# Channel sums on TensorE from the first product on, fewer folds on VectorE, the bias at mode zero and the pointwise part behind the first inverse folds

## The chip, the cores and the metric

The program runs on one core of a Trainium2 chip. A core has TensorE (PE in the rows: matmuls, with weight loads PEld beside them), VectorE (DVE), ScalarE (ACT), GpSimd (POOL) and SyncE (SP, which here issues the DMAs). They run their own instruction streams and meet at semaphores. The metric is the device time of one execution in microseconds (us), as the median of several.

## The reference

Two layers in float32 on an image x of 2 x 64 x 64 x 32. The first is an attention-like layer with three large projections and one output projection; it takes nearly all of the time and the change does not touch it. The second is a Fourier layer, and it is the end of the kernel:

```python
def _L1_conv_ref(x, kernel, conv_w, conv_b):
    x_ft = jnp.fft.rfftn(x, axes=(1, 2))
    x_low = x_ft[:, :kmax, :kmax, :]
    filt_low = jnp.einsum('bijc,coij->bijo', x_low, kernel)
    ...
    x_filt = jnp.fft.irfftn(x_filt_ft, axes=(1, 2))
    x_conv = jnp.einsum('bhwc,co->bhwo', x, conv_w) + conv_b
    return jax.nn.gelu(x_filt + x_conv)

x = x + _L0_conv_ref(_gn(x), ...)
x = x + _L1_conv_ref(_gn(x), L1_conv_kernel, L1_conv_conv_w, L1_conv_conv_b)
```

The low 16 x 16 modes of x are mixed over the 32 input channels by a complex weight per mode (the einsum over c), and a pointwise 32 x 32 product over the channels, with a bias, is added after the inverse transform.

## The kernel before, in words

Up to about 1571 us the kernel streams weight tiles, splits each in a high part (ACT) and a low part (DVE), and runs three matmuls per block on PE (lines 931, 932, 935). After that comes the tail, the Fourier layer. Its order is written out by hand, engine by engine; semaphores in the dictionary `tail` tie the engines together. An instruction that waits holds back everything behind it on its own engine.

The tail in order:

- **Forward modes.** PE multiplies by the grid matrix (`grid`, line 1066), DVE and POOL apply twiddle factors, PE folds them to modes (`fold`, line 1073). The last fold signals `modes`. Meanwhile ACT writes the normalised image `xp` and signals `xp`.
- **Pointwise part, first half.** PE writes the bias into the four output banks with a matmul of one row of ones against the bias row (line 1105, 1 x 512, four times). Then it turns `xp` in four groups of four transposes (`conv_turn`, line 1095) through banks 5 and 6; ACT copies each group to `xg_t` (line 525); PE multiplies each group by the weight `conv_q` into the output bank (`conv`, line 1101, 4 x 4 matmuls).
- **Mixing.** The complex product over 32 channels is done with three real products, `mac1`, `mac2` and `mac3`, each of 4096 columns (32 channels x 128). DVE makes each in two halves of 2048 columns (line 841) and adds the first 16 channels onto the last 16 (`fold_halves`, line 849). PE sums the remaining 16 channels with 16 matmuls against the identity (`channel_sum`, line 1119), 48 in all for the three. One such float32 matmul stands as two records in the trace; a transpose stands as one.
- **Filter.** DVE combines the three sums (lines 862 to 868), PE turns the result (line 1127) and ACT copies it to `filt_t` (line 527).
- **Inverse.** For each of four groups g: `fold_back(g)` on PE (line 1135, 4 matmuls, 8 records, into banks 4 to 7), eight products on DVE (`inverse_products`, line 879), two sums on POOL (lines 342 and 343, not for the last group), `grid_back(g)` on PE (line 1147, two matmuls into output bank g, four for the last group). Only two sets of banks and buffers exist, so `fold_back(g+2)` waits for the DVE products of group g, and `inverse_products(2)` for the POOL sums of group 0.
- **Out.** ACT's gelu (line 531), DVE's residual sum (line 886), and a DMA for each group.

On SP, the constants of the tail are loaded (lines 318 to 320: `end_const` and two small loads for bias and ones) ahead of the four loads of the last weight tile.

Of the kernel before, what the change touches and what calls it, by code (L numbers as in the profile page):

```python
# [18 lines left out]
B, H, W, C = 2, 64, 64, 32  # L19
P = 8  # L20
HEADS, DIM = 8, 32
GH, GW = H // P, W // P
# [3 lines left out]
M = PIX * HEADS  # L26
# [14 lines left out]
SG = 4  # L41
SP16 = PIX // SG
QP = 4
NQ = SP16 // QP
# [59 lines left out]
            np.concatenate(end, 1).astype(np.float32))  # L104


END_WIDTHS = [256, 64, 64, 16, 16, 64, 64, 128, 128, 128, 8, 1, 2048, 128]


def program(nc, x, Wq, Wk, Wv, Wo, bo, modes, conv_b, small_const, start_const, end_const, out):  # L110
    f32, f32r = mybir.dt.float32, mybir.dt.float32r
    ALU, ACT, AX = mybir.AluOpType, mybir.ActivationFunctionType, mybir.AxisListType
    v, s_, t_ = nc.vector, nc.scalar, nc.tensor
    ctx = ExitStack()
    with ctx:
# [21 lines left out]
        store = sb("store", [128, DIM * M])  # L137
# [22 lines left out]
        bank = [banks[:, i, :] for i in range(8)]  # L160
# [5 lines left out]
        ident, batch_mean = (const[:, 3 * PIX + 128 * i:3 * PIX + 128 * i + 128] for i in range(2))  # L166
# [25 lines left out]
        MAC = AB * C * C  # L192
# [10 lines left out]
        (grid_fwd, tw_c, tw_s, fold_re, fold_im, itw_c, itw_s, g_c, g_mc, g_ms,  # L203
         mode_w, constant_mode, fold_inv, conv_q) = ends
        fold_inv = fold_inv.rearrange("p (g r n) -> p g r n", g=SG, r=2)
        bias_q = store[0:1, at:at + SP16 * C]
        ones = store[0:1, at + SP16 * C:at + SP16 * C + 128]
        assert at + SP16 * C + 128 <= DIM * M

        place = [0]  # L210

        def scratch(n):
# [18 lines left out]
        mac1, mac2 = flat[:, 0:MAC], flat[:, MAC:2 * MAC]  # L231
        xg_t = [row_buf, col_buf, q_spec, prod_re]
# [21 lines left out]
        end_in, k_in, k_copied, k_summed = sem("end_in"), sem("k_in"), sem("k_copied"), sem("k_summed")  # L254
        stored = sem("stored")
        tail = {n: sem(f"tail_{n}") for n in (
            "x1", "xp", "weighted", "grid", "tw", "tw_sum", "modes", "xw", "cT", "cTs", "mac",
            "mac_part", "mac_sum", "filt_part", "filt", "fT", "fTs", "e", "eprod", "zsum", "sum", "gelu", "out")}


        GN_STEPS, GN_SUM, GN_VAR = 11, 4, 5
# [1 line left out]
        DVE_VAR = LN_END + 3  # L263
        GN2 = DVE_VAR + 6
        ACT_LN, ACT_LN2 = 2, 3
        END_LOADS = 3
        K_PART = MAC // (DIM - K_AT)
        X_TURN = (1, 2, 3, 4)
        GRID, MODES_BANK, GN_BANK = (4, 5, 6), 7, 0
# [13 lines left out]
        @block.sync  # L283
        def _(sp):
            def load(tile, g, src):

                need(sp, mm_done, subs_before(tile) + 2 * g - 2 * SLOTS + 2)
                slot = UNITS * tile[1] + g
                sp.dma_start(ring[:, slot, :], src).then_inc(arrived[slot], 16)

            def tile_rows(tile, w, d):
                for g in range(4):
                    load(tile, g, w[d, g])

# [24 lines left out]
            sp.dma_start(bias_q, conv_b[:, 0:SP16 * C]).then_inc(end_in, 16)  # L319
            sp.dma_start(ones, conv_b[:, SP16 * C:]).then_inc(end_in, 16)  # L320
            tile_rows(O_LAST, Wo, DIM - 1)

            for g in range(SG):
                sp.wait_ge(tail["out"], g + 1)
                sp.dma_start(out[:, g * SP16 * C:(g + 1) * SP16 * C], out_sb[:, g, :]).then_inc(stored, 16)
            sp.wait_ge(stored, 16 * SG)
# [20 lines left out]
        def _(act):  # L347
# [174 lines left out]
            last.then_inc(tail["xp"], 1)  # L522
            for g in range(SG):
                act.wait_ge(tail["cT"], g + 1)
                s_.activation(xg_t[g][:, :], bank[5 + g % 2][:, :], ACT.Copy).then_inc(tail["cTs"], 1)
            act.wait_ge(tail["fT"], 1)
            s_.activation(filt_t, bank[5][:, 0:256].rearrange("p (h n) -> p h n", h=2), ACT.Copy).then_inc(tail["fTs"], 1)
            for g in range(SG):
# [5 lines left out]
        def _(dve):  # L534
# [171 lines left out]
            last = DIM - 1  # L706
# [134 lines left out]
                    v.tensor_tensor(of_mac(dst)[:, part], of_mac(k)[:, part],  # L841
                                    x_at.to_broadcast([128, C * AB, C])[:, part], ALU.mult).then_inc(ready, 1)

            def fold_halves(dst, pieces, products_before):
                dve.wait_ge(tail["mac_part"], products_before)
                n = MAC // 2 // pieces
                for i in range(pieces):
                    a, b = dst[:, n * i:n * i + n], dst[:, MAC // 2 + n * i:MAC // 2 + n * i + n]
                    v.tensor_tensor(b, b, a, ALU.add).then_inc(tail["mac"], 1)

            products(mac1, k_re, xm[:, :, 0:1], tail["mac_part"])
            fold_halves(mac1, 1, 2)
            products(mac2, k_im, xneg.unsqueeze(2), tail["mac_part"])
            fold_halves(mac2, 1, 4)
            products(mac3, k_sum, xsum.unsqueeze(2), tail["mac_part"])
            fold_halves(mac3, 2, 6)

            by_fold = lambda a: a.rearrange("p (f o) -> p f o", f=AB)
            filt_of = filt.rearrange("p (o f r) -> p f o r", o=C, f=AB)
# [1 line left out]
            dve.wait_ge(tail["mac_sum"], 2)  # L861
            v.tensor_copy(filt_im, s_im).then_inc(tail["filt_part"], 1)
            dve.wait_ge(tail["filt_part"], 1)
            v.tensor_tensor(filt_of[:, :, :, 0], by_fold(s_re), by_fold(filt_im), ALU.add).then_inc(tail["filt"], 1)
            v.tensor_tensor(filt_im, filt_im, s_re, ALU.subtract).then_inc(tail["filt_part"], 1)
            dve.wait_ge(tail["filt_part"], 2)
            dve.wait_ge(tail["mac_sum"], 3)
# [28 lines left out]
        def _(pe):  # L896
# [177 lines left out]
                                         start=(ri == 0), stop=(ri == 1))  # L1074
                return last

            pe.wait_ge(end_in, 16 * END_LOADS)
            lag = 3
            for n in range(8 + lag):
                if n < 8:  # L1080
# [11 lines left out]
            def conv_turn(g):  # L1092
                need(pe, tail["cTs"], g - 1)
                for q in range(NQ):
                    last = t_.transpose(bank[5 + g % 2][:, bass.ts(q, 128)], xp[:, bass.ts(NQ * g + q, 128)], ident)
                last.then_inc(tail["cT"], 1)

            def conv(g):
                pe.wait_ge(tail["cTs"], g + 1)
                for q in range(NQ):  # L1100
                    t_.matmul(bank[g][:, bass.ts(q, 128)], xg_t[g][:, bass.ts(q, 128)], conv_q, start=False, stop=False)

            pe.wait_ge(tail["xp"], 1)
            for g in range(SG):
                t_.matmul(bank[g][:, :], ones, bias_q, start=True, stop=False)  # L1105
            pe.wait_ge(tail["xw"], 1)
            conv_turn(0)
            for g in range(SG):
                if g + 1 < SG:
                    conv_turn(g + 1)  # L1110
                conv(g)

            def channel_sum(dst, mac, pieces, ready):
                first = C // 2
                n = (C - first) // pieces
                for c in range(first, C):
                    if (c - first) % n == 0:
                        pe.wait_ge(tail["mac"], ready + (c - first) // n)
                    last = t_.matmul(bank[dst][:, 0:128], ident, mac[:, bass.ts(c, 128)], start=(c == first), stop=(c == C - 1))  # L1119
                last.then_inc(tail["mac_sum"], 1)  # L1120

            channel_sum(4, mac1, 1, 1)
            channel_sum(6, mac2, 1, 2)
            channel_sum(MODES_BANK, mac3, 2, 3)
            pe.wait_ge(tail["filt"], 2)
            for h in range(2):
                last = t_.transpose(bank[5][:, 128 * h:128 * h + 128], filt[:, 128 * h:128 * h + 128], ident)
# [22 lines left out]
            fold_back(0)  # L1150
            fold_back(1)
            for g in range(SG):
                if g + 2 < SG:
                    fold_back(g + 2)
                grid_back(g)
# [4 lines left out]
        "L1_conv_kernel", "L1_conv_conv_w", "L1_conv_conv_b"]  # L1160


_ON_CHIP = ["x", "L0_conv_Wq", "L0_conv_Wk", "L0_conv_Wv", "L0_conv_Wo", "L0_conv_bo", "L1_conv_kernel", "L1_conv_conv_b",
            "small_const", "start_const", "end_const"]


# [40 lines left out]
```

## Time and profile before

| | us |
|---|---|
| median of 3 runs | 1647.39 (1647.11 to 1648.27) |
| profiled execution, its own time | 1646.47 |
| its span in the trace | 1644.7 |
| PE busy | 1588.9 (97%) |
| DVE busy | 1474.5 (90%) |
| ACT busy | 1240.4 (75%) |

The profiled execution has its own time of 1646.47 us, of which 1.77 us lie around the span. Times of day in the rows are us from the start of the span. The busy shares are means over the whole kernel; the change is in the last 50 us, where they say little.

### The profile page before, as it was taken

Reading aid. Unit: us, or ns where it says so; the run is one execution under the profiler, and the core shown is the slowest. Engines: PE = TensorE matmul, PEld = TensorE weight load, DVE = VectorE, ACT = ScalarE, POOL = GpSimd, SP = SyncE. Lnnn points to the kernel's source line nnn. Section 1 sums busy time; section 2 is a strip of 40 time slices with the busy share of each in tenths; the row PEclk is TensorE's granted clock in tenths of the full one; section 3 lists DMA queues with packets and bytes.
Section 4 is the critical chain, followed back from the end, with each engine's and each line's share of the span. In section 5 each row is a group of like instructions: output and inputs, shape, how many; then the busy total and the mean of one; then the engine's idle time right before and its main releaser. Section 6 shows DMA issues by size and latency. Waiting matters only on the chain.

```text
span 1644.7 us, 22835 instructions
## 1 busy us (share of the span) xinstructions
PE 1588.9 (97%) x7894; PEld 1284.6 (78%) x7894; DVE 1474.5 (90%) x1076; ACT 1240.4 (75%) x950; POOL 18.9 (1%) x26
## 2 busy tenths in 40 slices
PE   2999999999999999999998999999999999999898
PEld 1778778778787787787776888888888888888776
DVE  6898898898898898898988999999999999999867
ACT  4978888878878888888857777777877777887621
POOL 0000000000000000000000000000000000000021
PEclk9999999999999999999998999999999999999979
DMA  6988898898898898898886999999999999999600
GB/s 266 337 344 335 330 345 333 331 349 334 329 346 333 331 346 333 332 352 328 337 332 234 382 379 374 377 376 378 381 375 377 377 382 363 422 391 378 266 1 26
DMA packets 75268, 544.41 MB, mean 331 GB/s; under 512 B 8370, under 2 KB 8627, under 8 KB 9396
## 3 DMA queue, kind: packets, MB, share of 16 engines
q1 hardware_dynamic: 74964, 542.92, 85.8%
q10 hardware_dynamic: 288, 1.28, 0.2%
q8 instruction: 9, 0.15, 0.0%
q14 instruction: 7, 0.06, 0.0%
HBM read 543.12 MB, written 1.05 MB: 331 GB/s over the span
## 4 chain that ended last, share of the span: by engine, by line
PE 93%; DVE 3%; ACT 2%; issue 1%; DMA 1%; POOL 0%; SPq 0%; DVEq 0%; ACTq 0%; POOLq 0%
PE bank L931 28%; PE bank L935 28%; PE bank L932 27%; PE bank L982 2%; PE bank L961 2%; PE bank L953 2%; ACT w_hi L356 1%; PE bank L1022 1%; DVE w_lo L632 1%; PE bank L1073 1%; PE bank L1119 1%; PE bank L1147 1%; DMA store<-in_x 1%; PE bank L1066 1%; PE bank L1105 0%
## 5 line engine op out<-in xcount | busy, mean ns | idle before, releaser
L632 DVE TENSOR_TENSOR w_lo<-arena,w_hi 128x2048 fp32r<-128x2048 f32 x512 | 1152.8, 2286 | 120.3 <-ACT w_hi L356 117.7
L356 ACT ACTIVATE w_hi<-arena 128x2048 fp32r<-128x2048 f32 x512 | 964.8, 1915 | 141.0 <-PE bank L935 134.7
L931 PE MATMUL bank<-w_hi,x_hi 128*128 128x512 f32 x1536 | 609.0, 396 | 1.9 <-DVE x_lo L619 1.9
L935 PE MATMUL bank<-w_hi,x_lo 128*128 128x512 f32 x1536 | 599.0, 390 | 0.8 <-DVE col_k L639 0.8
L932 PE MATMUL bank<-w_lo,x_hi 128*128 128x512 f32 x1536 | 598.8, 390 | 0.0
L931 PEld LDWEIGHTS bank<-w_hi,x_hi 128*128 128x128 f32 x1536 | 288.4, 188 | 73.6 <-DVE w_lo L632 12.4
L935 PEld LDWEIGHTS bank<-w_hi,x_lo 128*128 128x128 f32 x1536 | 288.3, 188 | 63.1 <-DVE col_k L639 1.2
L932 PEld LDWEIGHTS bank<-w_lo,x_hi 128*128 128x128 f32 x1536 | 288.7, 188 | 57.0
L931 PE MATMUL bank<-w_hi,o_hi 128*128 128x512 f32 x512 | 204.4, 399 | 14.5 <-DVE w_lo L632 14.5
L935 PE MATMUL bank<-w_hi,o_lo 128*128 128x512 f32 x512 | 201.2, 393 | 0.0
L932 PE MATMUL bank<-w_lo,o_hi 128*128 128x512 f32 x512 | 200.9, 392 | 0.0
L931 PEld LDWEIGHTS bank<-w_hi,o_hi 128*128 128x128 f32 x512 | 97.2, 190 | 34.9 <-issue 15.7
L935 PEld LDWEIGHTS bank<-w_hi,o_lo 128*128 128x128 f32 x512 | 97.0, 190 | 20.9
L932 PEld LDWEIGHTS bank<-w_lo,o_hi 128*128 128x128 f32 x512 | 97.4, 190 | 19.5
L462 ACT ACTIVATE o_hi<-col_buf 128x512 fp32r<-128x512 f32 x32 | 20.3, 633 | 110.2 <-PE bank L935 109.3
L392 ACT ACTIVATE row_buf<-bank 128x512 f32<-128x512 f32 x64 | 71.4, 1116 | 28.8 <-PE bank L935 27.9
L411 ACT ACTIVATE q_swap<-bank 32x512 f32<-32x512 f32 x128 | 75.6, 591 | 1.5
L451 ACT ACTIVATE row_buf<-bank 128x512 f32<-128x512 f32 x32 | 36.0, 1124 | 17.6 <-PE bank L935 17.6
L953 PE MATMUL bank<-const,row_buf 128*128 128x128 f32 x256 | 38.3, 272 | 0.0
L953 PEld LDWEIGHTS bank<-const,row_buf 128*128 128x128 f32 x256 | 31.6, 139 | 8.3
L456 ACT ACTIVATE q_spec<-prod_re,small 128x512 f32<-128x512 f32 x32 | 25.7, 804 | 7.8 <-DVE prod_re L733 7.8
L745 DVE TENSOR_TENSOR o_lo<-col_buf,o_hi 128x512 fp32r<-128x512 f32 x32 | 22.1, 690 | 7.2 <-ACT o_hi L462 5.6
(139 smaller groups left out, 728.9 us busy)
## 6 DMA issues: line engine op xcount, KB each, us to landing
arena<-in_L_conv_Wq SPq DMA_DIRECT2D x128, 1024.0 KB, 4.8
arena<-in_L_conv_Wk SPq DMA_DIRECT2D x128, 1024.0 KB, 4.8
arena<-in_L_conv_Wv SPq DMA_DIRECT2D x128, 1024.0 KB, 4.8
arena<-in_L_conv_Wo SPq DMA_DIRECT2D x128, 1024.0 KB, 4.8
store<-in_L_conv_kernel SPq DMA_DIRECT2D x1, 2048.0 KB, 14.9
store<-in_end_const SPq DMA_DIRECT2D x1, 1556.5 KB
store<-in_x SPq DMA_DIRECT2D x2, 512.0 KB, 7.1
store<-in_L_conv_bo ACTq DMA_DIRECT2D x1, 1024.0 KB, 9.3
```

Of the source, the lines that this page charges most:

```text
L356: s_.activation(w_hi[:, g, :], ring[:, slot, :], ACT.Copy).then_inc(hi_done, 1)
L392: s_.activation(to_chunks(row_buf), from_tile(acc), ACT.Copy).then_inc(row_ready, 1)
L411: last = s_.activation(halves(q_swap[dst:dst + 32, :]), q_modes[other:other + 32], ACT.Copy)
L451: s_.activation(to_chunks(row_buf), from_tile(acc), ACT.Copy).then_inc(v_row, 1)
L456: s_.activation(q_spec[:, :], prod_re[:, :], ACT.Identity, scale=ln2_row[:, 0, bass.ds(d, 1)], bias=ln2_row[:, 1, bass.ds(d, 1)]).then_inc ...
L632: v.tensor_tensor(w_lo[:, slot, :], ring[:, slot, :], w_hi[:, g, :].bitcast(f32), ALU.subtract).then_inc(lo_done, 1)
L931: t_.matmul(acc, a_hi, hi, start=start, stop=False)
L932: t_.matmul(acc, a_hi, lo, start=False, stop=False)
L935: last = t_.matmul(acc, a_lo, hi, start=False, stop=stop)
L953: last = t_.transpose(bank[COL][:, bass.ts(j, 128)], row_buf[:, bass.ts(j, 128)], ident)
L961: last = t_.matmul(modes[64 * half:64 * half + 64, h, :], fwd[rows], col[rows, bass.ts(half, 256)], start=True, stop=True)
L982: last = t_.matmul(back_y[64 * h:64 * h + 64, half, :], mat[rows], prod[rows, bass.ts(h, 256)], start=first, stop=not first)
```

## The change

The four bias matmuls and their two loads go; the bias is added to the filter at mode zero (`bias_rows`, 32 more columns of `end_const`) by a small DVE instruction. All 16 transposes of `xp` come together, right behind the forward modes, each group into its own output bank (0 to 3). The 16 pointwise matmuls move from there to behind `fold_back(0)` and `fold_back(1)`. Of the channel sums PE now takes all 32 channels of `mac1` (no fold), 24 of `mac2` (one fold of 1024 columns in place of 2048) and, as before, 16 of `mac3` (the fold of 2048 columns in four pieces of 512 in place of two of 1024). PE begins each sum as soon as the half of the product that it reads is there.

```diff
-            sp.dma_start(bias_q, conv_b[:, 0:SP16 * C]).then_inc(end_in, 16)
-            sp.dma_start(ones, conv_b[:, SP16 * C:]).then_inc(end_in, 16)
...
-                s_.activation(xg_t[g][:, :], bank[5 + g % 2][:, :], ACT.Copy).then_inc(tail["cTs"], 1)
+                s_.activation(xg_t[g][:, :], bank[g][:, :], ACT.Copy).then_inc(tail["cTs"], 1)
...
-            def fold_halves(dst, pieces, products_before):
+            def fold_in(dst, n, pieces, products_before):
+
                 dve.wait_ge(tail["mac_part"], products_before)
-                n = MAC // 2 // pieces
+                n //= pieces
                 for i in range(pieces):
                     a, b = dst[:, n * i:n * i + n], dst[:, MAC // 2 + n * i:MAC // 2 + n * i + n]
                     v.tensor_tensor(b, b, a, ALU.add).then_inc(tail["mac"], 1)
 
             products(mac1, k_re, xm[:, :, 0:1], tail["mac_part"])
-            fold_halves(mac1, 1, 2)
             products(mac2, k_im, xneg.unsqueeze(2), tail["mac_part"])
-            fold_halves(mac2, 1, 4)
+            fold_in(mac2, MAC // 4, 1, 4)
             products(mac3, k_sum, xsum.unsqueeze(2), tail["mac_part"])
-            fold_halves(mac3, 2, 6)
+            fold_in(mac3, MAC // 2, 4, 6)
...
-            v.tensor_tensor(filt_of[:, :, :, 0], by_fold(s_re), by_fold(filt_im), ALU.add).then_inc(tail["filt"], 1)
+            v.tensor_tensor(filt_of[:, :, :, 0], by_fold(s_re), by_fold(filt_im), ALU.add).then_inc(tail["filt_re"], 1)
+            dve.wait_ge(tail["filt_re"], 1)
+            v.tensor_tensor(filt_of[:, 0, :, 0], filt_of[:, 0, :, 0], bias_rows, ALU.add).then_inc(tail["filt"], 1)
...
+            def conv_turn(g):
+                for q in range(NQ):
+                    last = t_.transpose(bank[g][:, bass.ts(q, 128)], xp[:, bass.ts(NQ * g + q, 128)], ident)
+                last.then_inc(tail["cT"], 1)
+
-            pe.wait_ge(end_in, 16 * END_LOADS)
+            pe.wait_ge(end_in, 16)
...
-            pe.wait_ge(tail["xp"], 1)
-            for g in range(SG):
-                t_.matmul(bank[g][:, :], ones, bias_q, start=True, stop=False)
-            pe.wait_ge(tail["xw"], 1)
-            conv_turn(0)
-            for g in range(SG):
-                if g + 1 < SG:
-                    conv_turn(g + 1)
-                conv(g)
-
-            def channel_sum(dst, mac, pieces, ready):
...
-            channel_sum(4, mac1, 1, 1)
-            channel_sum(6, mac2, 1, 2)
-            channel_sum(MODES_BANK, mac3, 2, 3)
+            part, folded = tail["mac_part"], tail["mac"]
+            pe.wait_ge(tail["xw"], 1)
+            channel_sum(4, mac1, 0, {0: (part, 1), 16: (part, 2)})
+            channel_sum(6, mac2, 8, {8: (part, 3), 16: (folded, 1)})
+            channel_sum(MODES_BANK, mac3, 16, {16: (folded, 2), 20: (folded, 3), 24: (folded, 4), 28: (folded, 5)})
...
             fold_back(0)
             fold_back(1)
             for g in range(SG):
+                conv(g)
+            for g in range(SG):
                 if g + 2 < SG:
                     fold_back(g + 2)
                 grid_back(g)
```

On PE, from the last forward modes (L1073 before, L1070 after) to the first inverse folds (L1135, L1124), before: L1105 is the bias, L1095 the transposes, L1101 the pointwise matmuls, L1119 the channel sums, L1127 the turn of the filter.

```order
L1073 MATMUL bank<-store,arena 128x16 x16
L1105 MATMUL bank<-store 128x512 x4
L1095 MATMUL bank<-const,arena 128x128 x8
L1101 MATMUL bank<-store,row_buf 128x128 x4
L1095 MATMUL bank<-const,arena 128x128 x4
L1101 MATMUL bank<-store,col_buf 128x128 x4
...
L1119 MATMUL bank<-arena,const 128x128 x48
L1127 MATMUL bank<-const,arena 128x128 x2
L1135 MATMUL bank<-store,arena 128x256 x12
L1147 MATMUL bank<-arena,store 128x512 x2
```

The same stretch of PE in the change, where the transposes are L1076, the channel sums L1106, the pointwise matmuls L1100, the inverse folds L1124 and the inverse grid L1136.

```order
L1070 MATMUL bank<-store,arena 128x16 x16
L1076 MATMUL bank<-const,arena 128x128 x16
L1106 MATMUL bank<-arena,const 128x128 x72
L1116 MATMUL bank<-const,arena 128x128 x2
L1124 MATMUL bank<-store,arena 128x256 x8
L1100 MATMUL bank<-store,row_buf 128x128 x4
L1100 MATMUL bank<-store,col_buf 128x128 x4
L1100 MATMUL bank<-store,q_spec 128x128 x4
L1100 MATMUL bank<-store,prod_re 128x128 x4
L1124 MATMUL bank<-store,arena 128x256 x4
L1136 MATMUL bank<-arena,store 128x512 x2
```

The bias rows are gone, 16 transposes stand alone ahead of 72 sums in place of 48, and the pointwise matmuls stand between the second and the third inverse fold.

On DVE, the mixing and the filter before: L841 are halves of the products, L849 the folds, L862 to L868 the filter, L879 the inverse products.

```order
L841 TENSOR_TENSOR arena<-store,arena 128x2048 x2
L849 TENSOR_TENSOR arena<-arena 128x2048
...
L849 TENSOR_TENSOR arena<-arena 128x1024 x2
L862 COPY arena<-bank 128x128
L864 TENSOR_TENSOR arena<-bank,arena 128x4x32
L865 TENSOR_TENSOR arena<-arena,bank 128x128
L868 TENSOR_TENSOR arena<-bank,arena 128x4x32
L879 TENSOR_TENSOR arena<-bank,store 128x4x64 x32
```

And in the change, where the products are L836, the folds L845, the bias L861.

```order
L836 TENSOR_TENSOR arena<-store,arena 128x2048 x4
L845 TENSOR_TENSOR arena<-arena 128x1024
L836 TENSOR_TENSOR arena<-store,arena 128x2048 x2
L845 TENSOR_TENSOR arena<-arena 128x512 x4
L857 COPY arena<-bank 128x128
L859 TENSOR_TENSOR arena<-bank,arena 128x4x32
L861 TENSOR_TENSOR arena<-arena,store 128x32
L862 TENSOR_TENSOR arena<-arena,bank 128x128
L865 TENSOR_TENSOR arena<-bank,arena 128x4x32
```

The fold behind the first products is gone, the second is half as long, the third comes in four pieces, and one instruction of 32 columns stands in the filter.

## Rows read from the trace of the kernel before

**Rows 1.** The page: the span.
```profile
span 1644.7 us, 22835 instructions
```

**Rows 2.** Chain that ended last, from 1590 us: start, us, engine and line, records.
```profile
1595.32 7.12 PE bank L1105 x8
1602.44 1.90 PE bank L1095 x8
1604.34 1.91 PE bank L1101 x8
1606.24 0.71 PE bank L1095 x4
1606.96 0.89 PE bank L1101 x8
1607.85 0.44 PE bank L1095 x4
1608.29 1.85 PE bank L1101 x16
1610.13 10.73 PE bank L1119 x96
...
1629.72 1.98 PE bank L1147 x4
1631.71 1.73 PE bank L1135 x8
1633.43 7.13 PE bank L1147 x16
```

**Rows 3.** Windows of PE: stretch, its us, busy (records), granted clock, DMA.
```profile
1595.30:1606.00 10.70, 10.70 (x25) 0.50 0.00 0
1606.00:1607.00 1.00, 1.00 (x8) 0.66 0.00 0
1607.00:1620.90 13.90, 13.86 (x124) 1.00 0.00 1
```

**Rows 4.** Timeline of DVE in the mixing: start, busy us, line, shapes.
```profile
1595.88 0.28 DVE L827 SCALAR_TENSOR_TENSOR arena<-stat,store,arena 128x32 f32<-128x32 f32 x1
...
1596.66 4.49 DVE L841 TENSOR_TENSOR arena<-store,arena 128x2048 f32<-128x2048 f32 x2
...
1601.18 2.29 DVE L849 TENSOR_TENSOR arena<-arena 128x2048 f32<-128x2048 f32 x1
...
1614.64 2.36 DVE L849 TENSOR_TENSOR arena<-arena 128x1024 f32<-128x1024 f32 x2
1617.32 0.29 DVE L862 COPY arena<-bank 128x128 f32<-128x128 f32 x1 [0.32 <-PE bank L1119]
...
1620.96 0.39 DVE L868 TENSOR_TENSOR arena<-bank,arena 128x128 f32<-128x128 f32 x1 [2.81 <-PE bank L1119]
```

**Rows 5.** Timeline of the inverse, PE, DVE and POOL: idle before in brackets.
```profile
1622.32 3.73 PE L1135 MATMUL bank<-store,arena 128*128 128x256 f32 x16 [0.47 <-ACT arena L527]
1624.35 8.16 DVE L879 TENSOR_TENSOR arena<-bank,store 128x256 f32<-128x256 f32 x24 [3.00 <-PE bank L1135]
1627.14 2.00 PE L1135 MATMUL bank<-store,arena 128*128 128x256 f32 x8 [1.10 <-DVE arena L879]
...
1628.40 1.27 POOL L343 TENSOR_TENSOR arena<-arena 128x512 f32<-128x512 f32 x1
```

**Rows 6.** Timeline of PE at the kernel's start, where it first has work.
```profile
32.86 3.68 PE L919 MATMUL bank<-const,store 128*128 128x128 f32 x16 [18.27 <-DVE store L614]
37.47 0.50 PE L931 MATMUL bank<-w_hi,x_hi 128*128 128x512 f32 x1 [0.93 <-DVE x_lo L619]
37.80 0.39 PE L932 MATMUL bank<-w_lo,x_hi 128*128 128x512 f32 x1
```

**Rows 7.** Timeline of the last weight tile: PE's first matmul, ACT's fourth copy.
```profile
1558.06 0.76 PE L931 MATMUL bank<-w_hi,o_hi 128*128 128x512 f32 x1 [5.00 <-DVE w_lo L632]
...
1559.89 1.91 ACT L356 ACTIVATE w_hi<-arena 128x2048 fp32r<-128x2048 f32 x1 [0.55 <-DMA arena<-in_L_conv_Wo]
```

More of the change, by code:

```diff
@@ L104, in dft_constants, with program @@
             np.concatenate(end, 1).astype(np.float32))
-END_WIDTHS = [256, 64, 64, 16, 16, 64, 64, 128, 128, 128, 8, 1, 2048, 128]
-def program(nc, x, Wq, Wk, Wv, Wo, bo, modes, conv_b, small_const, start_const, end_const, out):
+END_WIDTHS = [256, 64, 64, 16, 16, 64, 64, 128, 128, 128, 8, 1, 2048, 128, 32]
+def program(nc, x, Wq, Wk, Wv, Wo, bo, modes, small_const, start_const, end_const, out):
     f32, f32r = mybir.dt.float32, mybir.dt.float32r
@@ L203, in program @@
         (grid_fwd, tw_c, tw_s, fold_re, fold_im, itw_c, itw_s, g_c, g_mc, g_ms,
-         mode_w, constant_mode, fold_inv, conv_q) = ends
+         mode_w, constant_mode, fold_inv, conv_q, bias_rows) = ends
         fold_inv = fold_inv.rearrange("p (g r n) -> p g r n", g=SG, r=2)
-        bias_q = store[0:1, at:at + SP16 * C]
-        ones = store[0:1, at + SP16 * C:at + SP16 * C + 128]
-        assert at + SP16 * C + 128 <= DIM * M
+        assert at <= DIM * M
         place = [0]
@@ L257, in program @@
             "x1", "xp", "weighted", "grid", "tw", "tw_sum", "modes", "xw", "cT", "cTs", "mac",
-            "mac_part", "mac_sum", "filt_part", "filt", "fT", "fTs", "e", "eprod", "zsum", "sum", "gelu", "out")}
+            "mac_part", "mac_sum", "filt_re", "filt_part", "filt", "fT", "fTs", "e", "eprod", "zsum", "sum", "gelu", "out")}
         GN_STEPS, GN_SUM, GN_VAR = 11, 4, 5
@@ L265, in program @@
         ACT_LN, ACT_LN2 = 2, 3
-        END_LOADS = 3
         K_PART = MAC // (DIM - K_AT)
@@ L1089, in _ @@
             last.then_inc(tail["modes"], 1)
[L1092 to L1096, printed above, removed]
+            pe.wait_ge(tail["xp"], 1)
+            for g in range(SG):
+                conv_turn(g)
             def conv(g):
@@ L1100, in conv, with channel_sum @@
                 for q in range(NQ):
-                    t_.matmul(bank[g][:, bass.ts(q, 128)], xg_t[g][:, bass.ts(q, 128)], conv_q, start=False, stop=False)
-            pe.wait_ge(tail["xp"], 1)
-            for g in range(SG):
-                t_.matmul(bank[g][:, :], ones, bias_q, start=True, stop=False)
-            pe.wait_ge(tail["xw"], 1)
-            conv_turn(0)
-            for g in range(SG):
-                if g + 1 < SG:
-                    conv_turn(g + 1)
-                conv(g)
-            def channel_sum(dst, mac, pieces, ready):
-                first = C // 2
-                n = (C - first) // pieces
+                    t_.matmul(bank[g][:, bass.ts(q, 128)], xg_t[g][:, bass.ts(q, 128)], conv_q, start=(q == 0), stop=False)
+            def channel_sum(dst, mac, first, waits):
                 for c in range(first, C):
-                    if (c - first) % n == 0:
-                        pe.wait_ge(tail["mac"], ready + (c - first) // n)
+                    if c in waits:
+                        pe.wait_ge(*waits[c])
                     last = t_.matmul(bank[dst][:, 0:128], ident, mac[:, bass.ts(c, 128)], start=(c == first), stop=(c == C - 1))
                 last.then_inc(tail["mac_sum"], 1)
-            channel_sum(4, mac1, 1, 1)
-            channel_sum(6, mac2, 1, 2)
-            channel_sum(MODES_BANK, mac3, 2, 3)
+            part, folded = tail["mac_part"], tail["mac"]
[3 more added lines that the diff above has]
+            channel_sum(MODES_BANK, mac3, 16, {16: (folded, 2), 20: (folded, 3), 24: (folded, 4), 28: (folded, 5)})
             pe.wait_ge(tail["filt"], 2)
@@ L1152, in _ @@
             for g in range(SG):
+                conv(g)
+            for g in range(SG):
                 if g + 2 < SG:
@@ L1160 @@
         "L1_conv_kernel", "L1_conv_conv_w", "L1_conv_conv_b"]
-_ON_CHIP = ["x", "L0_conv_Wq", "L0_conv_Wk", "L0_conv_Wv", "L0_conv_Wo", "L0_conv_bo", "L1_conv_kernel", "L1_conv_conv_b",
+_ON_CHIP = ["x", "L0_conv_Wq", "L0_conv_Wk", "L0_conv_Wv", "L0_conv_Wo", "L0_conv_bo", "L1_conv_kernel",
             "small_const", "start_const", "end_const"]
@@ L1192 @@
         [np.tile(arrays[f"L0_conv_ln2_{n}"], (128, 1)) for n in ("scale", "bias")], 1))
-    conv_b = np.tile(np.repeat(arrays["L1_conv_conv_b"], QP), NQ)
-    arrays["L1_conv_conv_b"] = np.concatenate([conv_b, np.ones(128, np.float32)])[None]
     conv_w = np.zeros((QP, C, C, QP), np.float32)
@@ L1199 @@
     arrays["start_const"], end = dft_constants()
-    arrays["end_const"] = np.ascontiguousarray(np.concatenate([end, conv_w.reshape(128, -1)], 1))
+    bias = np.zeros((128, C), np.float32)
+    bias[0::GH * GW] = arrays["L1_conv_conv_b"]
+    arrays["end_const"] = np.ascontiguousarray(np.concatenate([end, conv_w.reshape(128, -1), bias], 1))
     args = [nc.dram_tensor(f"in_{n}", a.shape, mybir.dt.float32, kind="ExternalInput").ap() for n, a in ((n, arrays[n]) for n in _ON_CHIP)]
```

## The prediction

> **What bounds the kernel now.** I read the page first, for the span against which times of day stand [rows 1]; then the chain of waits from 1590 us on, since the change touches nothing earlier; then the granted clock in the same stretch; then the timelines of DVE and of the inverse.
>
> The chain shows that from 1595.32 to 1620.86 us the end of the kernel hangs on PE alone [rows 2]: eight bias records (7.12), then transposes and pointwise matmuls in turn (1.90 + 1.91 + 0.71 + 0.89 + 0.44 + 1.85 = 7.70), then 96 records of the 48 channel sums (10.73). No wait stands between them. DVE has its first folded product at 1603.47 (the fold that begins at 1601.18) [rows 4], yet the first sum begins at 1610.13: PE is late, not DVE. DVE's last fold ends at 1617.00, and then DVE waits 2.81 for the last sum before it can finish the filter [rows 4].
>
> The second view matters as much: PE ran at the lower of its two clock levels (0.50, 1.2 GHz) to 1606.0, with PE busy all that time; the mean of 0.66 over the next us puts the rise to 2.4 GHz at 1606.68, and it stays there through the sums [rows 3]. So a transpose cost 0.2375 early (1.90 / 8) and 0.11 late (0.44 / 4), a pointwise matmul 0.4775 early (1.91 / 4), and a sum at the full clock 0.2235 (10.73 / 48) [rows 2].
>
> After the sums, the inverse is bound by PE too from 1629.72: 1.98, 1.73 and 7.13 without a gap [rows 2]. Ahead of it PE has room: the first two inverse folds end at 1626.05, the third waits until 1627.14 for DVE and ends at 1629.14, and the first grid matmul waits for POOL until 1629.72 (1628.40 + 1.27 and a hop) [rows 2, 5]. That is 1.09 + 0.58 us of gaps.
>
> **The change, part by part.**
>
> *Ahead of the sums.* The bias goes: 7.12 less. The pointwise matmuls go from here: 1.91 + 0.89 + 1.85 = 4.65 less. The 16 transposes stay, now all at the lower clock: 16 x 0.2375 = 3.80 in place of 3.05. The first sum may begin at 1595.32 + 3.80 = 1599.12, which is 11.01 earlier than 1610.13. Its data are there: the first half product ends at 1596.66 + 4.49 / 2 = 1598.91 [rows 4].
>
> *The sums.* 72 in place of 48: 72 x 0.2235 = 16.09 at the full clock. The open cost is when the clock rises. In the tail it rose 4.24 us after the first transpose (1602.44 to 1606.68), with transposes and pointwise matmuls in between [rows 2, 3]. At the kernel's start 16 transposes ran alone at 0.23 each (3.68 / 16), so at the lower clock to their end; the first matmul after them took 0.50 where the lower clock gives 0.76 [rows 6, 7], and the second 0.39. So the clock was up between 3.7 and 4.9 us after the first transpose. The change has the same 16 transposes. I take 4.24: rise at 1599.56; 0.44 us of sums run at 0.4775, which costs 0.44 / 0.4775 x 0.254 = 0.23. The bounds 3.7 and 4.9 move this by -0.2 and +0.4. End of the sums: 1599.12 + 16.09 + 0.23 = 1615.44, against 1620.86.
>
> The Trainium skill, in "TensorE: Matmul & The Clock Gate", section "Part 4: PE-mode transpose", speaks against this step: it says that transpose-mode work does not count as busy for the clock, so that it does not bring the full rate. The rows of the kernel's start say otherwise, as 16 transposes and nothing else stood ahead of the rise. By the row the sums end at 1615.44; by the rule at 1617.5, the first rival below.
>
> *Is DVE in time?* Four products from 1596.66 end at about 1605.65, the fold of 1024 columns (2.36 / 2 = 1.18) at 1606.83, two more products at 1611.32. A fold of 512 columns is not in the trace: at least a quarter of 2.29 = 0.57, at most 1.18. I take 0.62 (half of 1.18, with a little overhead, as the time goes with the columns: 2.29 and 1.18 for 2048 and 1024). The four pieces are there at 1611.94, 1612.56, 1613.18 and 1613.80; PE wants them at 1611.86, 1612.8, 1613.7 and 1614.5. A wait of 0.08 at most: end at 1615.5, so **5.35** earlier. At 1.18 each the last piece comes at 1616.04, the sums end at 1616.95, and the gain here is 3.9. Then DVE's filter: in the chain of 0.32, 0.39 and 0.28 the bias adds an instruction of 32 columns, between nothing and 0.39 (the dearest here), likely 0.28 as L827 [rows 4]. It ends near 1615.1 and hides behind the last sums, whose end L868 needs anyway; without that cover it would cost its 0.28.
>
> *The pointwise matmuls in the inverse.* 16 x 0.2235 = 3.58 at the full clock go behind the second inverse fold, into 1.67 us of gaps. Count from the start of the first inverse fold (1622.32 before). Pointwise from 3.73 to 7.31; the third fold, whose DVE products are there at 4.8, runs to 9.04; the first grid matmuls (POOL done at 7.35) to 10.75, where they ended at 9.39 before. The fourth fold ends at 12.48, the second grid at 14.2. The third grid needs POOL's last sums: DVE's third group waits for the third fold (9.1) and takes 8.16 / 3 = 2.72, POOL two times 1.27, so 14.4, much like the 0.29 of wait that 7.13 held before over 16 x 0.4275. End at 19.65, before 18.25: **1.4 later**. Bounds: 0, if the gaps swallow all of it, and 1.9 (3.58 - 1.67). Nothing else is queued behind: DVE is free from 15.3, and gelu, residual and the last DMA follow the last grid as before.
>
> *The loads.* Two small loads leave SP's queue ahead of the last weight tile, and 32 columns more are loaded in the large one. ACT's fourth copy waits 0.55 for its DMA, so at most 0.55 could be won; but PE reads that piece last, 36 matmuls of 0.23 after 1558.06, and the copy is ready at 1561.80 [rows 7]. I take 0; if the load came later instead, there are some 4 us of cover.
>
> **Sum.** -5.35 + 1.4 = -3.95. Against the execution's own 1646.47 that is 1642.5. This execution lies 0.92 below the median, so for the median 1647.39 - 3.95 = 1643.4.
>
> **The rivals.**
>
> (a) *The transposes do not lift the clock.* Then it rises only 4.24 us after the first sum, at 1603.36, and 8.9 sums run at 0.4775: +2.26 in place of +0.23, and the sums end at 1617.5. Gain 3.4 - 1.4 = 2.0, time 1645.4. For it: the forward folds and the bias matmuls kept PE busy up to 1602.44 at 0.50 [rows 3], so not every work lifts the clock. Against it: [rows 6].
>
> (b) *Slower: the clock stays down far into the sums.* Each sum at the lower clock costs 0.254 more. With all 72 at the full clock the sums would end at 1615.21, 5.65 early; less 1.4, that is used up by 16.7 slow ones (4.25 / 0.254), so it decides whether the rise comes before 1599.12 + 16.7 x 0.4775 = 1607.1. With all 72 low the kernel would take +14 us (1661). For it: PE was busy at 0.50 for all of 10.7 us before [rows 3]. Against it: sums of this very form ran 13.9 us at 1.00 [rows 3].
>
> (c) *DVE becomes the bound of the mixing.* If a 512-column fold costs as much as one of 1024, the gain is 3.9 - 1.4 = 2.5: 1644.9. Against it: 1.18 against 2.29 shows time going with columns.
>
> (d) *The pointwise matmuls cost nothing in the inverse.* Then 1642.0. For it: part of them does lie in gaps. Against it: PE has no gap from 1629.72 on in which it could catch up.
>
> **How the numbers follow.** Chances: forecast 0.68, (a) 0.14, (b) 0.04, (c) 0.08, (d) 0.06. The forecast's own range is 1642.7 to 1644.2, from its bounds on the clock and folds and from the spread of runs of about half a us. About 0.2%, 3.3 us, is what a measurement of this kernel can tell from no change. The forecast gives more than that about 17 times in 20 (0.58), (d) always; (a) and (c) lie within. So faster 0.64, same 0.32, slower 0.04. The range from 1642.0 to 1645.5 takes in (c), (d) and half of (a), and leaves out under 2 in 10.
>
> **What would show each step.** In the new profile: 16 transposes for about 3.8 us from about 1595.3; the granted clock up at about 1599.6 (later than 1603 is rival a); 72 sums, 144 records, ending near 1615.5 with no wait over 0.1 on DVE (a wait on the last folds is rival c); the filter's last DVE instruction still released by PE; the first inverse fold near 1617.1 and the last grid matmul 19.65 after it instead of 18.25 (18.25 is rival d). Wrong would be a clock that falls again between sums and inverse, or folds of 512 columns near 1.2 us.

## The result and the profile after

The change takes 1643.86 us in the median of 16 runs (1642.53 to 1645.26), against 1647.13 for the kernel before (16 runs, 1646.16 to 1648.27): 3.3 us less, ratio 0.9979 with a 95% interval of 0.9972 to 0.9986. The forecast was 3.95 less (1643.4). In a second comparison (e9 below) the ratio was 0.9975 (0.9965 to 0.9985).

The profiled execution after has a span of 1642.5 us, only 2.2 shorter than [rows 1]. Its last weight tile already began 0.92 later than in the profile before (1558.98 against 1558.06 [rows 7]), in code that did not change. So the stages are measured from the moment at which DVE reads the finished modes: 1595.42 before, 1596.32 after.

The chain of waits after, from that point (start, us, engine and line):

```profile
1597.56 2.30 DVE arena L836
...
1600.00 17.05 PE bank L1106 x144
...
1617.14 0.40 DVE arena L865
...
1618.49 3.73 PE bank L1124 x16
1622.22 3.57 PE bank L1100 x32
1625.79 1.48 PE bank L1124 x7
1627.27 1.22 POOL arena L338
...
1631.65 1.24 POOL arena L338
...
1632.93 5.43 PE bank L1136 x12
```

Beside [rows 2]: the 14.8 us of bias, transposes and pointwise matmuls ahead of the sums are gone from the chain; the sums (144 records) now begin as soon as DVE's first half product is there. They take 17.05 us, where 72 x 0.2235 would be 16.09. Behind the first two inverse folds the pointwise matmuls stand (L1100, 3.57), and then the chain leaves PE for POOL, which it did not from 1629.72 on in [rows 2].

The granted clock of PE in the same stretch (window, us, busy, clock, DMA):

```profile
1596.00:1600.00 4.00, 3.71 (x18) 0.50 0.00 0
1600.00:1601.00 1.00, 1.00 (x5) 0.50 0.00 0
1601.00:1602.00 1.00, 1.00 (x8) 0.75 0.00 0
1602.00:1603.00 1.00, 1.00 (x11) 1.00 0.00 0
```

The clock rises at 1601.5, 5.4 us after the first transpose (1596.06), and so the first 1.5 us of sums run at the lower level.

The timeline of PE and DVE in the mixing after (start, busy us, line, shapes, idle before):

```profile
1596.06 3.65 PE L1076 MATMUL bank<-const,arena 128*128 128x128 f32 x16
...
1600.00 17.03 PE L1106 MATMUL bank<-arena,const 128*128 128x128 f32 x144 [0.29 <-DVE arena L836]
1606.50 1.22 DVE L845 TENSOR_TENSOR arena<-arena 128x1024 f32<-128x1024 f32 x1
...
1612.16 2.50 DVE L845 TENSOR_TENSOR arena<-arena 128x512 f32<-128x512 f32 x4
...
1615.32 0.22 DVE L861 TENSOR_TENSOR arena<-arena,store 128x32 f32<-128x32 f32 x1
...
1617.14 0.39 DVE L865 TENSOR_TENSOR arena<-bank,arena 128x128 f32<-128x128 f32 x1 [1.42 <-PE bank L1106]
...
1627.56 2.74 DVE L876 TENSOR_TENSOR arena<-bank,store 128x256 f32<-128x256 f32 x8 [1.64 <-PE bank L1124]
```

Folds of 512 columns cost 0.625 each, the bias 0.22, and L865 still waits 1.42 for PE: in this profile, where the clock rose late, DVE is in time, as in [rows 4]. In e4 and e9 below it is not quite. New is the last row: DVE waits 1.64 for the third inverse fold, which stood behind the pointwise matmuls.

### The profile page after: what moved, and what is told of

The parts are those of the page before. It is cut to its first block, busy times and chain, and to the rows that moved or that the text cites. A ratio compares the mean times of both kernels' runs of the same rounds, so it can differ in the third digit from the quotient of the medians.

```text
span 1642.5 us, 22916 instructions
## 1 busy us (share of the span) xinstructions
PE 1588.5 (97%) x7934; PEld 1289.5 (79%) x7934; DVE 1472.0 (90%) x1078; ACT 1240.7 (76%) x950; POOL 18.9 (1%) x26
## 4 chain that ended last, share of the span: by engine, by line
PE 93%; DVE 3%; ACT 2%; issue 1%; DMA 1%; POOL 0%; POOLq 0%; SPq 0%; DVEq 0%; ACTq 0%
PE bank L928 28%; PE bank L932 28%; PE bank L929 28%; PE bank L979 2%; PE bank L958 2%; PE bank L950 2%; PE bank L1106 1%; ACT w_hi L351 1%; PE bank L1019 1%; DVE w_lo L627 1%; PE bank L1070 1%; DMA store<-in_x 1%; PE bank L1063 0%; PE bank L1136 0%; PE bank L1124 0%
## 5 line engine op out<-in xcount | busy, mean ns | idle before, releaser
L457 ACT ACTIVATE o_hi<-col_buf 128x512 fp32r<-128x512 f32 x32 | 20.3, 633 | 110.3 <-PE bank L932 109.4
```

## The experiments

Every kernel below was compared with the kernel before on the same chip. "A" is the time from DVE's first instruction on the modes to PE's first inverse fold, "B" from there to the end of the last grid matmul, both from the one profile of the run. In all of them the sums end about 1.4 us before A does.

| kernel | A | B | A + B against before | timed ratio (95%) |
|---|---|---|---|---|
| before | 26.90 | 18.25 | | |
| the change | 22.17 | 19.87 | -3.1 | 0.9979 (0.9972 to 0.9986) |
| e1 bias alone | 25.80 | 18.26 | -1.1 | 0.9989 (0.9980 to 0.9998) |
| e2 old division of the sums | 27.43 | 19.86 | +2.1 | 1.0006 (0.9996 to 1.0015) |
| e3 pointwise part ahead of the sums | 24.82 | 18.26 | -2.1 | 0.9986 (0.9976 to 0.9995) |
| e4 no pointwise part | 21.88 | 18.25 | -5.0 | 0.9964 (0.9951 to 0.9976) |
| e5 pointwise part dealt out | 21.88 | 18.90 | -4.4 | 0.9972 (0.9962 to 0.9982) |
| e6 dealt out, 68 sums | 22.41 | 18.25 | -4.5 | 0.9973 (0.9963 to 0.9984) |
| e7 96 sums | 26.93 | 19.87 | +1.7 | 1.0010 (1.0000 to 1.0019) |
| e8 old division, waits filled | 25.80 | 19.87 | +0.5 | 1.0007 (0.9998 to 1.0016) |
| e9 the change again | 21.87 | 19.86 | -3.4 | 0.9975 (0.9965 to 0.9985) |
| e10 as e6, again | 22.41 | 18.26 | -4.5 | 0.9967 (0.9955 to 0.9979) |
| e11 forward stage filled | 23.08 | 18.26 | -3.8 | 0.9947 (0.9935 to 0.9959) |
| e12 filled twice | 23.09 | 18.24 | -3.8 | 0.9953 (0.9939 to 0.9967) |

In e11 and e12 the stage ahead of A is changed too, so A + B doesn't hold their whole gain.

**e1, the bias alone**, on the kernel before (the other bias edits as in the change):

```diff
-            for g in range(SG):
-                t_.matmul(bank[g][:, :], ones, bias_q, start=True, stop=False)
```

> The kernel before with the bias edit alone: no bias matmuls, the bias added to the filter at mode zero. Theory: PE gets 7.1 us that it can't use, as DVE's folds then release the sums (the last fold ended 21.7 us after the forward modes, and 8 sums follow at 0.22), so the sums end about 23.5 us after the forward modes where before they ended at 25.55: 2.0 us faster, 1645.1, if the clock holds through PE's waits for the folds. Rival: the bias was the whole gain; then 3.3 us faster like the full change. Second rival: the clock falls while PE waits, the last sums run at 0.48 each, and nothing is gained.

Measured 0.9989, about 1.8 us faster. PE's sums in its timeline:

```profile
1603.25 3.84 PE L1114 MATMUL bank<-arena,const 128*128 128x128 f32 x32
1609.98 5.26 PE L1114 MATMUL bank<-arena,const 128*128 128x128 f32 x32 [2.89 <-DVE arena L844]
1615.64 3.84 PE L1114 MATMUL bank<-arena,const 128*128 128x128 f32 x32 [0.40 <-DVE arena L844]
```

The theory holds: of the 7.1 us that PE gets back only 1.1 shorten A, as DVE is next in line. PE waits 2.89 and 0.40 for the folds and 0.99 ahead of its transposes. The clock fell in the wait of 2.89 and the second group took 5.26 for 3.84, but the last group was late by DVE alone. The forecast stage end was 0.9 too early: I had let 8 sums follow the last fold, but PE starts the 16 at the fold's first piece.

**e2, the old division** (48 sums, all folds) in the changed order:

```diff
+            fold_in(mac1, MAC // 2, 1, 2)
...
-            fold_in(mac2, MAC // 4, 1, 4)
+            fold_in(mac2, MAC // 2, 1, 4)
...
-            channel_sum(4, mac1, 0, {0: (part, 1), 16: (part, 2)})
+            channel_sum(4, mac1, 16, {16: (folded, 1)})
```

> The change with the old division of the sums: all three products folded on DVE, 48 sums on PE; bias, transposes and pointwise part as in the change. Theory: DVE's last fold again sets the end of the sums, about 23.5 us after the forward modes (20.8 in the change), and the pointwise part still costs 1.6 in the inverse, so about 0.4 us faster than before (1646.7). Rival: the division does nothing and the order does all; then 3.3 us faster, as the change.

Measured 1.0006: no gain to be seen, where 0.4 us was expected (the interval takes in 0.4, the stages with +2.1 speak against it). PE's timeline and its clock say why:

```profile
1595.82 3.65 PE L1077 MATMUL bank<-const,arena 128*128 128x128 f32 x16
1604.29 10.47 PE L1107 MATMUL bank<-arena,const 128*128 128x128 f32 x64 [4.81 <-DVE arena L845]
1616.59 5.46 PE L1107 MATMUL bank<-arena,const 128*128 128x128 f32 x32 [1.83 <-DVE arena L845]
```

```profile
1599.00:1600.00 1.00, 0.47 (x3) 0.50 0.00 0
1600.00:1601.00 1.00, 0.00 (x0) 0.96 0.00 0
1601.00:1603.00 2.00, 0.00 (x0) 1.00 0.00 0
1603.00:1604.00 1.00, 0.00 (x0) 0.75 0.00 0
1604.00:1610.00 6.00, 5.71 (x27) 0.50 0.00 0
```

The 16 transposes end at 1599.47, PE then does nothing until 1604.29, and the clock rises at 1600.08, with no other matmul behind the transposes. Then it falls at 1603.5, in the wait, and the sums start at 1.2 GHz. The sums end 26.0 us after the modes are read where 23.5 was expected: the last group took 5.46 for 3.84, which is 1.6, and the other 0.9 is that of e1, 16 sums behind the fold's first piece. So without the new division the rest of the change shows no gain. By this profile the division helps in two ways: DVE has less to do, and PE has no waits in which its clock falls.

**e3, the pointwise part ahead of the sums:**

```diff
             pe.wait_ge(tail["xw"], 1)
+            for g in range(SG):
+                conv(g)
             channel_sum(4, mac1, 0, {0: (part, 1), 16: (part, 2)})
...
             fold_back(1)
-            for g in range(SG):
-                conv(g)
```

> The change with the 16 pointwise matmuls put back ahead of the sums, behind the transposes. Theory: they hold the sums back by 3.6 us or, as part of them runs at the lower clock, 4.3, but help to lift the clock, so the sums end 24.3 us after the forward modes; the inverse is as short as before (18.25 us). In sum 1.2 us faster than before (1645.9), so 2 us slower than the change. Rival: the place of the pointwise part is of no account, since PE does the same work; then 3.3 us faster.

Measured 0.9986, 2.3 us faster than before, so 1 to 2 slower than the change (0.9979, 0.9975; by the stages 1.0 to 1.3; the intervals overlap). The chain has PE without a gap:

```profile
1595.48 3.49 PE bank L1076 x16
1598.97 3.89 PE bank L1100 x32
1602.86 16.09 PE bank L1106 x144
```

72 sums at the full clock take 16.09 us, the very term of the prediction. The pointwise part takes 3.89 here, but A is only 2.65 longer than in the change's first profile and 2.95 longer than in e9. PE no longer waits 0.29 for DVE's first product, and its sums run at the full clock from the first to the last without a stop. Against that stands the 1.6 that the inverse gets shorter, so the place matters by about 1 us, half of the 2 that was expected.

**e4, no pointwise part** (its 16 matmuls are left out, so the result lacks the pointwise product; the first grid matmul of each group starts its bank in their place):

> The change with the 16 pointwise matmuls left out: the pointwise part of the reference is not computed (the bias is). It prices the step alone. Theory: the inverse shrinks from 19.87 to 18.25 us as before the change, and the sums still end 20.8 us after the forward modes, so 4.7 to 4.9 us faster than before (1642.3). Rival: the gaps swallowed the pointwise part, and leaving it out gives nothing beyond the change's 3.3.

Measured 0.9964, 5.9 us faster than before (4.0 to 8.1). Its chain in the inverse:

```profile
1628.48 1.98 PE bank L1136 x4
1630.46 1.73 PE bank L1124 x8
1632.19 7.13 PE bank L1136 x16
```

These are the 1.98, 1.73 and 7.13 of [rows 2] to the hundredth, and B is 18.25 again. So the pointwise part costs 19.87 - 18.25 = 1.62 in the inverse; forecast was 1.4.

Ahead of the inverse e4 is the change itself, and its chain shows what the first profile did not:

```profile
1615.03 0.70 DVE arena L845
...
1615.77 3.85 PE bank L1106 x32
```

The clock rose here at 1602.93, 0.06 us after the first sum began. PE had done with the second product before the third was folded, and the last 16 sums waited for DVE's first fold of 512 columns. A is 21.88, so the forecast's 21.55 (26.90 - 5.35) isn't reached even with nearly all sums at the full clock.

**e5, the pointwise part dealt out** over PE's waits, by a counter over the 16 matmuls:

```diff
+            conv(2)
             pe.wait_ge(tail["filt"], 2)
...
+            conv(2)
             pe.wait_ge(tail["fTs"], 1)
...
             fold_back(1)
-            for g in range(SG):
-                conv(g)
+            conv(5)
...
+                if g == 0:
+                    conv(3)
+                if g == 2:
+                    conv(4)
                 grid_back(g)
```

> The change with the 16 pointwise matmuls dealt out over PE's waits: 2 behind the sums, 2 behind the turn of the filter, 5 behind the second inverse fold, 3 behind the third, 4 ahead of the third grid. Theory: the price of the pointwise part in the inverse (1.6 us) is that it stood ahead of the third inverse fold, whose result DVE, then POOL, then PE's third grid wait for; with the third fold back at its place 12 of the 16 lie in waits, 4 cost 0.9 less a wait of 0.3. The last grid ends 18.9 us after the first inverse fold (19.87 in the change, 18.25 before): 1.0 us faster than the change, 4.2 faster than before (1643). Rival: PE is simply the bound of the inverse and the work costs the same wherever it stands; then as the change, 3.3.

Measured 0.9972 and B = 18.90, as forecast. The chain:

```profile
1621.29 1.11 PE bank L1104 x10
1622.40 1.99 PE bank L1131 x8
1624.39 0.67 PE bank L1104 x6
```

The third fold (L1131) starts 4.84 us after the first, as in the kernel before (4.82); the five pointwise matmuls ahead of it fill the wait. That B is 0.97 shorter than in the change doesn't refute the rival, that PE is simply the bound of the inverse. Four of the 16 matmuls went into waits ahead of the inverse, and 4 x 0.2235 = 0.89 of the 0.97 is theirs. The cost is each time the matmuls' own time less some 2 us that PE's waits take in: 3.58 - 1.96 = 1.62 for 16 in the change, 2.68 - 2.03 = 0.65 for 12 here. So the amount in the inverse counts; that the order counts beyond it is not shown.

**e6 and e10, dealt out, with 68 sums:** 12 channels of `mac2` folded, four pointwise matmuls in the wait ahead of the third sum, none ahead of the third grid.

```diff
-            fold_in(mac2, MAC // 4, 1, 4)
+            fold_in(mac2, 3 * MAC // 8, 1, 4)
...
-            channel_sum(6, mac2, 8, {8: (part, 3), 16: (folded, 1)})
+            channel_sum(6, mac2, 12, {12: (part, 3), 16: (folded, 1)})
+            conv(4)
```

> As the run before, with 12 channels of the second product folded in place of 8, so 68 sums; PE then waits about 0.9 us for the third product's first fold, and 4 pointwise matmuls go into that wait. Theory: the sums end as in the change (20.8 us after the forward modes), now released by DVE and with 4 pointwise matmuls done on the way, and the inverse takes 18.25 us: 4.9 us faster than before (1642.3). Rival: DVE, with 0.6 us more to do, delays the sums by as much, and the gain is that of the run before.

> The run with 68 sums and the pointwise matmuls dealt out over the waits, once more beside the change. Theory: 1.2 to 1.6 us faster than the change on the same chip (18.25 us of inverse in place of 19.87, sums within 0.3), 4.6 faster than before. Rival: the two runs on different chips differed by chance, and here they are equal.

> The change itself once more, as the measure for the two runs beside it on the same chip. Theory: 3.3 us faster than before, ratio 0.998; sums end 20.4 to 20.8 us after the modes are read, by when the clock rises (3.8 to 5.3 us after the first transpose in the profiles so far); 19.87 us of inverse. Rival: the first profile's late rise of the clock, 5.3 us, is the rule, and with it 20.8.

Measured 0.9973 and 0.9967; beside e10 on one chip the change (e9) had 0.9975, and the medians were 1642.01 and 1643.61. The intervals overlap, so the 1.6 us between them rest on the medians; the six executions of e10 took 1641.92 to 1643.17, the eight of e9 1642.67 to 1644.45, and the profiles differ by 1.1 (A + B of 40.67 against 41.73). The chain of e6 shows the balance:

```profile
1611.64 0.70 DVE arena L845
...
1612.39 3.85 PE bank L1111 x32
```

The last sums are now released by DVE's fold, and B is back at 18.25 with all 16 matmuls hidden, eight of them ahead of the inverse. Against e5 little is won in sum, as e6's rival had it: DVE does more, A gets 0.53 longer, and B gets 0.65 shorter.

The clock in e9, the change again:

```profile
1598.00:1599.00 1.00, 0.71 (x4) 0.54 0.00 0
1599.00:1600.00 1.00, 1.00 (x11) 1.00 0.00 0
```

It rises at 1598.92, 4.2 us after the first transpose (1594.72) and 0.26 after the first sum. The chain has the sums in two pieces:

```profile
1598.66 12.87 PE bank L1106 x112
...
1611.56 3.85 PE bank L1106 x32
```

As in e4, the last 16 begin when DVE's first fold of 512 columns is done (1610.81 + 0.70). A is 21.87, so the clock, which rose earlier than forecast, isn't what was lost here.

**e7, no folds, 96 sums on PE:**

```diff
-            fold_in(mac2, MAC // 4, 1, 4)
-            fold_in(mac3, MAC // 2, 4, 6)
...
+            channel_sum(6, mac2, 0, {0: (part, 3), 16: (part, 4)})
+            channel_sum(MODES_BANK, mac3, 0, {0: (part, 5), 16: (part, 6)})
```

> The change with no folds at all: 96 sums on PE, DVE makes only the products. Theory: PE is the bound of the sums in the change, so 24 more cost 24 x 0.2235 = 5.4 us: sums end 26.2 us after the forward modes, 2 us slower than before. Rival: DVE's folds were what held the sums, then the change's 20.8 or better.

Measured 1.0010, 1.6 us slower than before. Its row in the chain:

```profile
1600.85 21.81 PE bank L1104 x192
```

96 sums take 21.81 against 17.05 for the 72 of the change's first profile, so 4.8 more, or 0.20 for each added sum; that profile had more of its sums ahead of the clock's rise. With more sums PE is the bound, with fewer (e6) DVE. The change stands at the balance: PE is the bound in its first profile, DVE's first fold of 512 in e4 and e9.

**e8, the old division with PE's waits filled** by transposes whose results nothing reads:

```diff
+            keep(36)
             channel_sum(4, mac1, 16, {16: (folded, 1)})
+            keep(24)
             channel_sum(6, mac2, 16, {16: (folded, 2)})
+            keep(15)
             channel_sum(MODES_BANK, mac3, 16, {16: (folded, 3), 24: (folded, 4)})
```

> The change with the old division (48 sums, all folds on DVE) and with 75 transposes, whose results nothing reads, in PE's three waits for the folds. Theory: the old division was slower than forecast as the clock fell in PE's waits (at 1603.5 and 1617.2) and sums ran at 0.48; kept busy, PE stays at the full clock and the sums end 24.1 us after the forward modes, not 26.1: 1 us faster than the old division alone was against before minus 1, so about 0.5 to 1 us faster than before. Rival: the fall of the clock is not tied to the waits, or transposes do not hold it; then as without them, 1 us slower than before.

Measured 1.0007, so no faster than before and not to be told from e2 (1.0006). The expectation's sum was wrong: it left out that B stays 1.6 longer, and with it the stages give +0.5. Within the profile the theory holds:

```profile
1600.00:1601.00 1.00, 1.00 (x8) 0.66 0.00 0
1601.00:1622.00 21.00, 19.52 (x166) 1.00 0.00 1
```

The clock stays up through all three groups of sums, and A is 1.6 shorter than in e2 and the same 25.80 as in e1. The timed runs show less of it: by the medians e2 is 0.95 slower than before and e8 0.64. Part of that lies in the executions that were profiled, as e2's took 0.55 more than its median and e8's 0.36 less. The mean granted clock over an execution was 0.984 to 0.987 in e2's eleven and 0.988 to 0.989 in e8's, so it was higher with the filler each time. Why the medians differ by 0.3 only is open.

**e11 and e12, the forward stage filled.** The kernel of e6 with transposes of the identity between the forward grids and folds, and in e12 with 14 more ahead of the first sum.

```diff
+                    keep(8)
                     pe.wait_ge(tail["x1"], NB)
...
                 if n >= lag:
+                    keep(6 if n < 8 else 3)
                     last = fold(n - lag)
...
+            keep(14, 5)
             channel_sum(4, mac1, 0, {0: (part, 1), 16: (part, 2)})
```

> The run before it with 47 transposes of the identity, whose results nothing reads, between the forward grid matmuls and folds, where the clock fell to 1.2 GHz at about 1579 in every profile so far. Theory: transposes in that stretch hold the clock as they did between the sums; at the full clock the stage's pairs of four grid and eight fold records take some 2.0 us and the filler 0.7 in place of 3.4, and the last 32 fold records 4.5 to 5 in place of 6.65; the transposes and first sums run at the full clock too: 3 to 5 us faster than without, 7 to 9 faster than before. Rival: filler holds nothing or costs what it gives back, as each transpose at 1.2 GHz takes 0.24 us: 47 of them make it up to 11 us slower than without.

> The run with the filled forward stage, with 14 more transposes of the identity in the wait of 2 us that PE now has ahead of the first sum, where its clock fell (at 1596.3, up again at 1599.5). Theory: the wait is filled, the clock stays at 2.4 GHz through all sums, they end DVE-released as in the run with 68 sums (21.0 us after the modes are read, 21.6 without the second filler): 0.6 to 0.9 us faster than with the first filler alone, 9.3 faster than before. Rival: the sums are bound by DVE by then, and the second filler gives nothing.

e11 measured 0.9947, 8.7 us faster than before: the fastest kernel here. The chain of its forward stage, one pair of grid and fold with its filler (L1081), and the clock:

```profile
1580.70 0.96 PE bank L1063 x4
1581.66 0.66 PE bank L1081 x6
1582.32 0.80 PE bank L1070 x8
```

```profile
1571.00:1591.00 20.00, 19.94 (x151) 1.00 0.01 2
...
1596.00:1597.00 1.00, 1.00 (x9) 0.74 0.00 0
1597.00:1599.00 2.00, 2.00 (x12) 0.50 0.00 0
```

In the profiles without filler the clock had fallen between 1578.4 and 1582.5. A pair takes 2.42 with its filler where e9's takes 3.41 (1.89 + 1.52) at 1.2 GHz, and DVE reads the modes at 1591.58, 20.3 us after the first forward grid matmul (24.4 in the kernel before). The clock then fell at 1596.48, 1.2 us behind a wait of 2.0 us for DVE's first product. e12 was to close that wait and missed: 0.9953, no better than e11. In its profile the clock fell earlier, at 1591.76, at the thin end of the forward stage, in code that it shares with e11:

```profile
1591.00:1592.00 1.00, 1.00 (x10) 0.88 0.00 0
1592.00:1598.00 6.00, 6.00 (x30) 0.50 0.00 0
```

So with three transposes to eight fold records the clock stayed up in e11's profile and fell in e12's. Of e12's five executions two took 1638.5, as e11, and three 1640.9 to 1641.6, the profiled one among them. What more filler there would do is open.

## Why the prediction came out

- **PE is late, not DVE; the way to the sums gets 11 us shorter.** Right in size: the first sum began 3.68 us after the modes were read (forecast 3.70, 14.71 before). That it agrees to 0.02 is luck. The forecast had the transposes' end set this moment; they took 3.65 (forecast 3.80) and were done 0.29 earlier, and DVE's first half product released the sums.
- **When the clock rises.** The step's value was right, its bounds were too narrow. With the transposes first, the rise came 4.0 to 4.6 us after the first of them in eight profiles (4.24 was taken), but 5.4 in the change's own first profile and 5.15 in e8, above the bound of 4.9; in e1, with pointwise matmuls between, it was 3.3, below the bound of 3.7. In the first profile 1.5 us of sums ran at the lower clock where 0.44 was put, and A was 22.17 against 21.87 in e9. Rival (a) fell: in e2 the clock rose with 16 transposes done and no other matmul behind them. "TensorE: Matmul & The Clock Gate" of the Trainium skill says in its section "Part 4: PE-mode transpose" that transpose-mode work doesn't bring the full clock; e2's rise at 1600.08 speaks against it.
- **The sums' rate and DVE's cover.** The rate was right: 16.09 for 72 sums (e3), 0.625 for a fold of 512, 0.22 for the bias, hidden. Rival (c) fell with the row of 2.50 for four folds, though its sign, a wait on those folds, showed in e4 and e9; rival (b) fell with the rise itself. The stage still lost 0.3 to 0.6 on the forecast 5.35: A fell by 5.03 (e9) and 4.73 (first profile). In the first profile the late rise did it. In e4 and e9 it was the term for the last 16 sums: DVE's first piece came when forecast (16.54 us after the modes were read in e4, forecast 16.52), but from there to the end of the sums it took 3.89, where the working left 3.56. The 16 sums took 3.85 of it, as behind a stop of PE in e6, against 3.59 in an unbroken stream in e11.
- **The pointwise matmuls in the inverse.** The mechanism was right: PE's gaps take in a part, the rest is paid. The size was 1.4 and measured 1.62 (e4 against the change). The working had the third grid start 14.4 after the first inverse fold; it started at 14.44, released by POOL after a wait of 0.25, and its group then took 5.43 where the forecast end of 19.65 left 5.25. Rival (d) fell. That the third fold is pushed back, with DVE and POOL behind it, shows in this wait of 0.25; most of the 1.62 is PE's own work, by the counting at e5.
- **The loads.** Right: ACT's fourth copy still waits for its DMA, 0.56 after and 0.55 before [rows 7].
- **The sum.** Forecast -3.95; stages -3.1 and -3.4; timed -3.3. The terms that were mis-sized are the sums' stage (0.6 by the late rise in the first profile, 0.3 by the last 16 sums in e9) and the inverse (0.2). That the forecast time of 1643.4 lies within 0.5 of the measured 1643.86 is in part luck, as the kernel before also took 0.26 less in this comparison (1647.13 against 1647.39).

## What to carry to other kernels

When an engine is bound in one stage and waits in another, move work into its waits, and count first how much they take in: 16 matmuls of 3.58 us cost 2.65 to 2.95 ahead of the sums, 1.62 in the inverse with its 2 us of waits, and 0.65 when four of them went into waits elsewhere. Divide a reduction between PE and DVE so that both end together: here 24 more sums on PE cost 4.8 us (e7), and one longer fold on DVE 0.53 of A (e6). Read the granted clock beside every PE stage, as a sum cost 0.2235 at the full clock and a matmul of the same form 0.4775 where it was down [rows 2, 3].

## What the runs showed of the hardware

- In e2 the clock rose 0.6 us behind sixteen float32 transposes, with PE idle by then, while before the change PE ran 7.1 us of bias matmuls at 1.2 GHz from end to end, reported busy throughout [rows 2, 3].
- Work of no use can pay: 47 transposes in the forward stage, some 5 us of PE time, held the clock up there and made the kernel 3.2 us faster by the medians on one chip (e11 1638.79, e10 without them 1642.01).
- At the full clock sixteen float32 sums took 3.85 us when PE had stopped ahead of them (e4, e6) and 3.59 in an unbroken stream (e11), so a stop cost 0.26 beyond its wait.
